# Pairing adjacency groups in a PSUM bank, with a longer ring of one-hots, in a graph network's first aggregation

## The chip, the core and the metric

One core of one Trainium2 chip runs the whole kernel. The metric is the device time of one execution in microseconds, without the profiler; lower is better. Three runs of the kernel before gave 1637.73, 1641.89 and 1642.34 us.

## What is computed

A graph layer over 6250 nodes of 256 features and 100000 edges sorted by destination, then a mixture of experts, each with its residual:

```python
h = _gcn_conv(layernorm(x), W1, row, col, n_nodes)     # sum over edges (and a self loop) of xl[row] * norm
h = relu(_batchnorm(h, g1, b1))
h = _gcn_conv(h, W2, row, col, n_nodes)
x = x + relu(_batchnorm(h, g2, b2) + res)
H = gelu(layernorm(x) @ fW1 + fb1)                     # 1024 wide
probs = softmax(H @ Wg + bg); e = argmax(probs)
x = x + probs[e] * (H @ Wd[e] + bd[e])
```

Each convolution sums, for every node, the rows of its neighbours with weights from the degrees. That sum over edges is the aggregation, done twice: over 256 features before W1 and over 256 after W2.

## The kernel before

The nodes form 49 blocks of 128. For most destination blocks (29 in the first aggregation, 30 in the second) the sum is a dense product: a matrix of edge counts, 128 destinations by 6250 sources, times the table of all nodes' rows, as 49 matmuls of 128 x 128 by 128 x 512 (high and low half of the 256 features side by side), which add up in one PSUM bank (`t_main`, L1267). The other blocks are gathered: POOL fetches the source rows of 17 x 128 edges per block by indirect DMA (`p_main`, L1335), in batches of six, six and five, into six slots, and PE sums them with one-hots of the destinations (L1216). A slot comes free when PE has used it.

**The counts are built in the first aggregation** while the dense products run, block by block, kept in three slots of SBUF (`m.adj`), and stored to DRAM for the second aggregation, which loads them back. A block of 128 destinations takes 26 windows of five nodes, three windows a group, so nine groups (`GPB`). For a window DVE makes two one-hots from the sorted edges (`one_hots`): `oh_r` says which of 128 rows, `oh_k` which of the columns; counts of three nodes are packed into one fp32 number, in three bytes of it. PE multiplies them (`build_group`, L993 and L994): the three windows of a group touch 245 columns and overlap, so there are five short products a group. ACT copies the 245 packed columns of PSUM out as 735 bytes turned into fp16 (`keep_built`, L1010; the block's last group has only eight nodes and takes two small copies, L1012). DVE then adds the self loops to the diagonal in four pieces a block (`self_loops`, L1022), and SP stores each piece (L1372).

**The rings.** The one-hots have four slots (`OHR`): DVE waits before group n until group n - 4 is built. The packed counts have three PSUM banks, one group each: PE waits before group n until ACT has copied group n - 3 (`s_adj`).

**The order is written by hand.** In step i of the first aggregation PE runs the dense products of one block; at every fourth of the 49 it builds one group of the next block (nine a step, `AHEAD`), at the 6th, 22nd and 38th it takes a batch of gathered rows, at the 12th it transposes the block of the step before (`turn_dense`, L1228), at the 20th finished gathered blocks (L1235). ACT and DVE walk through 14 spots a step. ACT's first is `a_dense_lo` (L1294): it scales the low half of the block just finished into `tmp_d`; then its copies stand at the spots 0, 1, 3, 4, 6, 7, 9, 10, 12, with `a_out` (L1302) at the 4th. DVE makes the one-hots of the groups at the same spots, each followed by a self loop piece where one is due (`loops_after`), the gathered one-hots (L1081) at 0, 4 and 9, and at spot 6 `v_dense_out` (L1088), which adds the high half to `tmp_d`; PE's transposes wait for that. A step starts only when its block has all four self loop pieces.

**The opening** (0 to 118 us) finds each node's first edge, normalises, builds the first block. DVE's first instructions fill the unused rows 96 to 127 of the one-hot rings with constants (L554 to L557), before anything else of the opening that DVE does.

Of the kernel before, what the change touches and what calls it, by code (L numbers as in the profile page):

```python
# [19 lines left out]
ACT = mybir.ActivationFunctionType  # L20
# [19 lines left out]
KEYS = ROLES * WIN * NT // PACK  # L40
NWIN = -(-P // WIN)
GPB = -(-NWIN // ROLES)
STEPS = 14
SPOTS = (0, 1, 3, 4, 6, 7, 9, 10, 12)
AHEAD = len(SPOTS)
DENSE = (29, 30)
LAG = (3, 1)
NADJ = max(DENSE)
# [207 lines left out]
def prepare(nc, m, a):  # L256
# [33 lines left out]
    take = Place(m, m.work)  # L290
# [18 lines left out]
    assert take.next <= m.work + 8192  # L309
# [238 lines left out]
    def vector(dve):  # L548
# [3 lines left out]
        dve.memset(src_i[FULL:P, :], 0).then_inc(s_pad, 1)  # L552
        dve.memset(m.x[:, NT - 1, :], 0.0).then_inc(s_xtail, 1)
        dve.memset(m.agg.oh_r[96:P, :, :, :], 1.0)  # L554
        dve.memset(m.agg.oh_k[96:P, :, :, NT:], BASEONE)
        dve.memset(m.agg.oh_k[96:P, :, 0, 0:NT], BASEONE)
        dve.memset(m.agg.oh_k[96:P, :, 1:, 0:NT], 0.0)  # L557
        dve.memset(ones16[:, :], 1.0)
        dve.memset(m.ones[:, :], 1.0)
        link(dve.memset(first[:, NT:NT + 1], float(NE)))  # L560
# [213 lines left out]
def groups_of(step):  # L774

    if step < 0:
        return range(0)
    return range(min(GPB + AHEAD * step, GPB * NADJ), min(GPB + AHEAD * (step + 1), GPB * NADJ))


PIECES = ((0, 30, 1), (30, 75, 4), (75, 105, 6), (105, P, GPB - 1))
NPIECE = len(PIECES)
QUARTERS = (12, 24, 36)
assert len(QUARTERS) == NPIECE - 1
# [17 lines left out]
def aggregate_tensors(m):  # L802

    a = Names()
    take = Place(m, m.work)
    m.oh_g, m.tmp_d = take("oh_g", [P, GOR, BT, P], F16), take("tmp_d", [P, 2, C], F32)
    x_at = take.next
    a.oh_r, a.oh_k = take("oh_r", [P, OHR, ROLES, P], F16), take("oh_k", [P, OHR, ROLES, 3 * NT], F16)
# [9 lines left out]
    a.tmp = m.tmp_d  # L818
# [148 lines left out]
def one_hots(dve, m, n):  # L967

    a = m.agg
    k, g = ORDER[n // GPB], n % GPB  # L970
    some = slice(0, P - 1)
    if n >= OHR:
        dve.wait_ge(a.s_build, n - OHR + 1)
    for i in windows_of(g):
        half, j, _ = window(i)
        w, (c0, c1) = 2 * (k - NBUILT) + half, span(i)
        dve.tensor_scalar(a.oh_r[some, n % OHR, i % ROLES, :], m.iota_r[some, :], m.keyrem[some, 1, j, w:w + 1], None, ALU.is_equal)  # L977
        last = dve.tensor_scalar(a.oh_k[some, n % OHR, i % ROLES, 0:c1 - c0], m.iota_k[some, c0:c1], m.keyrem[some, 0, j, w:w + 1],  # L978
                                 m.keyrem[some, 2, j, w:w + 1], ALU.is_equal, ALU.mult)
    last.then_inc(a.s_oh, 1)  # L980


def build_group(pe, m, n):

    a, g = m.agg, n % GPB
    pe.wait_ge(a.s_oh, n + 1)
    if n >= 3:
        pe.wait_ge(a.s_adj, n - 2)
    bank, made = m.ps[:, n % 3, :], 0
    for i in windows_of(g):  # L990
        rows, keys, (c0, c1) = a.oh_r[:, n % OHR, i % ROLES, :], a.oh_k[:, n % OHR, i % ROLES, :], span(i)
        if made > c0:
            pe.matmul(bank[:, c0:made], rows, keys[:, 0:made - c0], start=False, stop=True)  # L993
        last = pe.matmul(bank[:, made:c1], rows, keys[:, made - c0:c1 - c0], start=True, stop=i == windows_of(g)[-1])  # L994
        made = c1
    last.then_inc(a.s_build, 1)


def keep_built(act, m, n):

    a = m.agg
    q, g = divmod(n, GPB)
    if g == 0 and q >= 3:
        act.wait_ge(a.s_kept[q % 3], 16 * NPIECE * (q // 3))
    act.wait_ge(a.s_build, n + 1)
    counts = m.ps[:, n % 3, 0:KEYS].bitcast(U8).rearrange("r (g c k) -> r g k c", c=NT, k=4)
    d0 = ROLES * WIN * g
    whole, rest = divmod(min(ROLES * WIN, P - d0), PACK)
# [7 lines left out]
def self_loops(dve, m, q, piece):  # L1016

    a = m.agg
    d0, d1, last = PIECES[piece]
    dve.wait_ge(a.s_adj, GPB * q + last + 1)  # L1020
    diag = m.adj[:, q % 3, d0:d1, ORDER[q]]
    dve.tensor_tensor(diag, diag, m.id16[:, d0:d1], ALU.add).then_inc(a.s_loop, 1)  # L1022

# [1 line left out]
def loops_after(dve, m, n):  # L1025

    q, g = divmod(n, GPB)
    if g == 0 and q > 1:
        self_loops(dve, m, q - 1, 2)
    if g == 2 and q > 1:  # L1030
        self_loops(dve, m, q - 1, 3)
    if g in (4, 7):
        self_loops(dve, m, q, (4, 7).index(g))


def aggregate(nc, m, args, second, table, agg, dis, lead=None):
# [48 lines left out]
    def v_dense_out(dve, i):  # L1085
        b = p.dense[i]
        dve.wait_ge(a.s_dhi, blk0 + i + 1)
        dve.scalar_tensor_tensor(m.tmp_d[:, i % 2, :], m.ps[:, 3 + i % 2, 0:C], dis[:, b:b + 1], m.tmp_d[:, i % 2, :],  # L1088
                                 ALU.mult, ALU.add).then_inc(a.s_dev, 1)

    def v_gather_out(dve, g):
# [43 lines left out]
    def v_again(dve):  # L1135
# [29 lines left out]
        def each(it):  # L1165
# [54 lines left out]
    def turn_dense(pe, b):  # L1220
# [52 lines left out]
    def t_again(pe):  # L1273

        def each(it):
# [20 lines left out]
    def a_gather_lo(act, g):
        act.wait_ge(a.s_gused, bat0 + PT * (g + 1))
# [1339 lines left out]
```

## Time and profile before

| | us |
|---|---|
| median of three runs | 1641.89 (1637.73 to 1642.34) |
| span of the profiled execution, first to last instruction | 1907.0 |
| opening | 0 to 118 |
| first aggregation, 29 steps | 118 to 710 |
| linear layers | 710 to 878 |
| second aggregation, 30 steps | 878 to 1400 |
| experts and routing | 1400 to 1907 |

The profiled execution's own time is its span; what lies around it isn't given apart. It is 265 us longer than the median of the runs, which are taken without the profiler. Spans and waits below are those of the profiled execution. Busy time of an engine is the time in its instructions; PE's matmuls overlap, so their starts tell more than their durations. A wait has the engine and line that waited, and what ended the wait: an instruction, "remote" (a signal whose sender isn't found), or "issue" (nothing that the profile shows).

### The profile page before, as it was taken

Reading aid. Unit: us, or ns where it says so; the run is one execution under the profiler, and the core shown is the slowest. Engines: PE = TensorE matmul, PEld = TensorE weight load, DVE = VectorE, ACT = ScalarE, POOL = GpSimd, SP = SyncE. Lnnn points to the kernel's source line nnn. Section 1 sums busy time; section 2 is a strip of 40 time slices with the busy share of each in tenths; the row PEclk is TensorE's granted clock in tenths of the full one; section 3 lists DMA queues with packets and bytes.
Section 4 is the critical chain, followed back from the end, with each engine's and each line's share of the span. In section 5 each row is a group of like instructions: output and inputs, shape, how many; then the busy total and the mean of one; then the engine's idle time right before and its main releaser. Section 6 shows DMA issues by size and latency. Waiting matters only on the chain. (4 is left out here: it accounts for less than half of the span.)

```text
span 1907.0 us, 34432 instructions
## 1 busy us (share of the span) xinstructions
PE 1557.8 (82%) x10941; PEld 1058.3 (55%) x10942; DVE 1104.1 (58%) x3885; ACT 824.5 (43%) x1557; POOL 984.3 (52%) x1085
## 2 busy tenths in 40 slices
PE   7344989878988899897588888888977998958998
PEld 7322545444544459795255545454555665536776
DVE  8664767756766666673022333333247676767775
ACT  5432434333433345573123332222138776745665
POOL 2433566656666600155566666666312455555776
PEclk9566999989999999899699999899989999978999
DMA  9253455545555530046577888788558733349993
GB/s 330 54 196 104 162 161 182 164 156 163 174 170 160 164 111 11 0 163 203 166 243 251 287 284 292 265 281 268 181 157 282 267 140 140 138 179 240 276 282 88
DMA packets 206713, 359.14 MB, mean 188 GB/s; under 512 B 30484, under 2 KB 132959, under 8 KB 206312
## 3 DMA queue, kind: packets, MB, share of 16 engines
q1 hardware_dynamic: 154072, 223.72, 35.8%
q0 software_dynamic: 44432, 126.17, 21.1%
q10 hardware_dynamic: 8064, 7.46, 1.8%
q8 instruction: 75, 1.23, 0.3%
q14 instruction: 70, 0.57, 0.1%
HBM read 228.46 MB, written 129.72 MB: 188 GB/s over the span
## 5 line engine op out<-in xcount | busy, mean ns | idle before, releaser
L1335 POOL DMA_INDIRECT grows<-table_dram,gsrc x663 | 643.4, 971 | 432.1 <-issue 188.6
L1267 PE MATMUL ps<-table,adj 128*128 128x512 f16 x2891 | 747.2, 397 | 47.4 <-issue 42.6
L1267 PEld LDWEIGHTS ps<-table,adj 128*128 128x128 f16 x2891 | 392.0, 144 | 257.2 <-issue 95.3
L977 DVE TENSOR_SCALAR oh_r<-iota_r,keyrem 127x128 f16<-127x128 f16 x780 | 206.5, 268 | 135.6 <-PE ps L994 68.5
L1010 ACT ACTIVATE adj<-ps 128x735 f16<-128x735 uint8 (+1 forms) x270 | 190.1, 749 | 205.7 <-PE ps L994 133.4
L978 DVE TENSOR_SCALAR oh_k<-iota_k,keyrem 127x98 f16<-127x98 f16 (+1 forms) x780 | 251.1, 325 | 0.0
L1088 DVE SCALAR_TENSOR_TENSOR tmp_d<-ps,roots,tmp_d 128x256 f32<-128x256 f32 x30 | 14.5, 484 | 294.5 <-ACT tmp_d L1294 201.9
L1216 PE MATMUL ps<-grows,oh_g 128*128 128x512 f16 x663 | 165.1, 384 | 0.9 <-DMA grows<-table_dram,gsrc 0.9
L994 PE MATMUL ps<-oh_k,oh_r 128*128 128x98 f16 x780 | 91.3, 203 | 85.9 <-issue 33.5
L2557 PE MATMUL ps<-wd,h_hi 128*128 x896 | 152.0, 275 | 10.7 <-DVE h_lo L2604 10.7
L994 PEld LDWEIGHTS ps<-oh_k,oh_r 128*128 128x128 f16 x780 | 71.9, 101 | 124.4 <-issue 75.9
L2557 PE MATMUL ps<-wd,h_lo 128*128 x448 | 122.8, 274 | 0.0
L1294 ACT ACTIVATE tmp_d<-ps,roots 128x256 f32<-128x256 f32 x30 | 14.2, 474 | 247.8 <-remote 185.8
L1081 DVE TENSOR_SCALAR oh_g<-iota_r,gloc 128x128 f16<-128x128 f16 x663 | 120.5, 271 | 0.3 <-DVE cv_raw L942 0.2
L1216 PEld LDWEIGHTS ps<-grows,oh_g 128*128 128x128 f16 x663 | 65.7, 99 | 79.3 <-issue 5.8
L2195 PE MATMUL ps<-q_xt_hi,fw_parts 128*128 128x512 f16 (+1 forms) x416 | 103.7, 371 | 4.8 <-DVE wg L1787 3.1
L2334 DVE SCALAR_TENSOR_TENSOR q_h_lo<-q_hf,beta,q_h_hi 128x512 f16<-128x512 f32 (+1 forms) x104 | 74.9, 720 | 53.1 <-ACT q_h_hi L2274 37.1
L2263 ACT ACTIVATE q_hf<-ps,b1f,unscale 128x512 f32<-128x512 f32 (+1 forms) x104 | 78.4, 754 | 59.5 <-PE ps L2195 56.5
L2537 POOL DMA_INDIRECT out<-out_rows,token x56 | 75.9, 1355 | 46.5 <-POOL out_rows L2534 40.7
L2557 PEld LDWEIGHTS ps<-wd,h_hi 128*128 128x128 f16 x896 | 84.4, 98 | 27.5 <-issue 11.0
L1302 ACT ACTIVATE agg<-ps 128x256 f32<-128x256 f32 x98 | 38.1, 389 | 140.1 <-remote 70.9
L1294 ACT ACTIVATE tmp_d<-ps,disA 128x256 f32<-128x256 f32 x29 | 13.8, 475 | 179.3 <-remote 162.4
(419 smaller groups left out, 2985.5 us busy)
## 6 DMA issues: line engine op xcount, KB each, us to landing
kept<-sorted_h SPq DMA_DIRECT2D x224, 128.0 KB
adj_dram<-adj SPq DMA_DIRECT2D x60, 367.5 KB
adj<-adj_dram SPq DMA_DIRECT2D x56, 367.5 KB
adj_dram<-adj SPq DMA_DIRECT2D x30, 551.2 KB
cv_raw<-fwd SPq DMA_DIRECT2D x64, 256.0 KB
adj<-adj_dram SPq DMA_DIRECT2D x28, 551.2 KB
table_dram<-table SPq DMA_DIRECT2D x13, 896.0 KB, 4.1
grows<-table_dram,gsrc POOLq DMA_INDIRECT x663
```

Of the source, the lines that this page charges most:

```text
L977: dve.tensor_scalar(a.oh_r[some, n % OHR, i % ROLES, :], m.iota_r[some, :], m.keyrem[some, 1, j, w:w + 1], None, ALU.is_equal)
L978: last = dve.tensor_scalar(a.oh_k[some, n % OHR, i % ROLES, 0:c1 - c0], m.iota_k[some, c0:c1], m.keyrem[some, 0, j, w:w + 1], m.keyrem[som ...
L994: last = pe.matmul(bank[:, made:c1], rows, keys[:, made - c0:c1 - c0], start=True, stop=i == windows_of(g)[-1])
L1010: last = act.activation(to(0, whole, PACK), counts[:, 0:whole, 0:PACK, :], ACT.Copy)
L1081: last = dve.tensor_scalar(m.oh_g[:, n % GOR, j, :], m.iota_r[:, :], m.gloc[:, g, part * BT + j:part * BT + j + 1], None, ALU.is_equal)
L1216: last = pe.matmul(acc, m.oh_g[:, n % GOR, j, :], m.grows[:, n % GR, j, :], start=False, stop=part == PT - 1 and j == PARTS[part] - 1)
L1267: last = pe.matmul(acc, adj[:, :, c], table[:, c, :], start=c == 0, stop=c == NT - 1)
L1335: pool.indirect_dma_start(m.grows[:, n % GR, j, :], None, m.table_dram, bass.IndirectOffsetOnAxis(ap=m.gsrc[:, g, part * BT + j:part * BT ...
L2195: last = pe.matmul(m.ps[:, c % UB, 0:wide], m.w1[:, 2 * k + half, w, at:at + P], x[:, i % 2, k, 0:wide], start=q == 0 and k == 0, stop=q = ...
L2263: act.activation(hf[:, c % HFR, 0:wide], m.ps[:, c % UB, 0:wide], ACT.Gelu, bias=m.b1f[:, h:h + 1], scale=m.unscale[:, 0:1]).then_inc(s_ge ...
L2537: pool.indirect_dma_start(a.out, bass.IndirectOffsetOnAxis(ap=token[:, q:q + 1], axis=0), outt[:, q % HB, :], None, bounds_check=N - 1, oo ...
L2557: last = pe.matmul(acc, h[:, q % HB, c, :], w[:, c // 2, half, c % 2, :], start=False, stop=h is h_lo and c == KH - 1)
```

## The change

Two groups share one bank (a unit): 490 columns side by side, and ACT copies them in one instruction of up to 1470 bytes; a block has five units, the last of a single group. PE asks for a free bank once a unit (`unit_of`), ACT's signal `s_adj` counts units. The one-hot ring has seven slots and moves to another place in SBUF; `oh_k` is stored without gaps, 343 columns a slot. The first four steps build ten groups instead of nine (`EXTRA`), so that from then on the building is four groups further ahead. The pieces of the self loops end at unit borders and stand in DVE's order behind the groups 1, 3, 5 and 7 instead of 0, 2, 4 and 7. `tmp_d` and the opening's scratch move in SBUF. The products for a group stay as they were but for a stop flag. The diff's core:

```diff
+UNIT = 2
+UPB = -(-GPB // UNIT)
+UNITS = 3
+KEY_AT = (0, 2 * NT, 5 * NT)
+KEY_COLS = 7 * NT
-SPOTS = (0, 1, 3, 4, 6, 7, 9, 10, 12)
-AHEAD = len(SPOTS)
+SPOTS = (0, 1, 3, 4, 6, 7, 9, 10, 12, 13)
+AHEAD = GPB
+EXTRA = 4
-OHR = 4
+OHR = 7
...
-        dve.memset(m.agg.oh_k[96:P, :, :, NT:], BASEONE)
-        dve.memset(m.agg.oh_k[96:P, :, 0, 0:NT], BASEONE)
-        dve.memset(m.agg.oh_k[96:P, :, 1:, 0:NT], 0.0)
+        dve.memset(m.agg.oh_k[96:P, :, KEY_AT[0]:KEY_AT[1]], BASEONE)
+        for role in (1, 2):
+            dve.memset(m.agg.oh_k[96:P, :, KEY_AT[role]:KEY_AT[role] + NT], 0.0)
+        dve.memset(m.agg.oh_k[96:P, :, KEY_AT[1] + NT:KEY_AT[2]], BASEONE)
+        dve.memset(m.agg.oh_k[96:P, :, KEY_AT[2] + NT:KEY_COLS], BASEONE)
...
-    return range(min(GPB + AHEAD * step, GPB * NADJ), min(GPB + AHEAD * (step + 1), GPB * NADJ))
-PIECES = ((0, 30, 1), (30, 75, 4), (75, 105, 6), (105, P, GPB - 1))
+    start = lambda k: min(GPB + AHEAD * k + min(k, EXTRA), GPB * NADJ)
+    return range(start(step), start(step + 1))
+PIECES = ((0, 30, 0), (30, 60, 1), (60, 90, 2), (90, P, UPB - 1))
...
+def unit_of(n):
+    q, g = divmod(n, GPB)
+    return UPB * q + g // UNIT, g % UNIT == 0, g % UNIT == UNIT - 1 or g == GPB - 1
...
     pe.wait_ge(a.s_oh, n + 1)
-    if n >= 3:
-        pe.wait_ge(a.s_adj, n - 2)
-    bank, made = m.ps[:, n % 3, :], 0
+    if opens and unit >= UNITS:
+        pe.wait_ge(a.s_adj, unit - UNITS + 1)
+    bank, made = m.ps[:, unit % UNITS, g % UNIT * KEYS:(g % UNIT + 1) * KEYS], 0
...
+    if not closes:
+        return
+    g0 = g - g % UNIT
-    if g == 0 and q >= 3:
+    if g0 == 0 and q >= 3:
         act.wait_ge(a.s_kept[q % 3], 16 * NPIECE * (q // 3))
...
-    dve.wait_ge(a.s_adj, GPB * q + last + 1)
+    dve.wait_ge(a.s_adj, UPB * q + last + 1)
...
-    if g == 0 and q > 1:
-        self_loops(dve, m, q - 1, 2)
-    if g == 2 and q > 1:
-        self_loops(dve, m, q - 1, 3)
-    if g in (4, 7):
-        self_loops(dve, m, q, (4, 7).index(g))
+    if g in (1, 3) and q > 1:
+        self_loops(dve, m, q - 1, 2 + (1, 3).index(g))
+    if g in (5, 7):
+        self_loops(dve, m, q, (5, 7).index(g))
```

## Rows read from the trace of the kernel before

**Rows 1.** Window of the first aggregation: busy us (count) of PE, PEld, DVE, ACT, POOL; clock; DMA.
```profile
180.00:710.00 530.00, 457.21 (x2960) 276.14 (x2958) 372.54 (x1894) 203.10 (x366) 294.24 (x306) 0.96 0.50 161
```

**Rows 2.** Dense products of both aggregations: ns min/median/max, first and last start in us.
```profile
L1267 PE MATMUL ps<-table,adj x1421: 376/379/645, 118.0 to 709.2; 128*128 128x512 f16 x178
...
L1267 PE MATMUL ps<-table,adj x1470: 376/379/643, 877.5 to 1397.1; 128*128 128x512 f16 x184
```

**Rows 3.** Timeline, a step without gathers: start, us, instruction, count, [idle before <-releaser].
```profile
184.69 1.06 PE L1267 MATMUL ps<-table,adj 128*128 128x512 f16 x4
...
185.76 1.06 PE L1267 MATMUL ps<-table,adj 128*128 128x512 f16 x4
...
193.39 3.87 PE L1267 MATMUL ps<-table,adj 128*128 128x512 f16 x17
...
197.26 1.06 PE L1267 MATMUL ps<-table,adj 128*128 128x512 f16 x4
...
197.30 0.47 ACT L1294 ACTIVATE tmp_d<-ps,disA 128x256 f32<-128x256 f32 x1 [3.15 <-PE ps L1267]
```

**Rows 4.** Timeline, the start of a step with gathers.
```profile
292.99 1.06 PE L1267 MATMUL ps<-table,adj 128*128 128x512 f16 x4
...
296.42 0.47 ACT L1294 ACTIVATE tmp_d<-ps,disA 128x256 f32<-128x256 f32 x1 [6.17 <-remote]
...
297.72 0.20 PE L994 MATMUL ps<-oh_k,oh_r 128*128 128x98 f16 x1 [0.26 <-ACT adj L1010]
...
298.28 0.30 DVE L1022 TENSOR_TENSOR adj<-adj,id 128x30 f16<-128x30 f16 x1 [0.40 <-ACT adj L1010]
298.41 0.47 DVE L1088 SCALAR_TENSOR_TENSOR tmp_d<-ps,disA,tmp_d 128x256 f32<-128x256 f32 x1
...
298.94 0.44 PE L1228 MATMUL ps<-id,tmp_d 128*128 128x128 f32 x2 [0.90 <-DVE tmp_d L1088]
```

**Rows 5.** Timeline of PE in a step during a long run of gathers.
```profile
268.16 1.06 PE L1267 MATMUL ps<-table,adj 128*128 128x512 f16 x4
...
274.76 0.20 PE L994 MATMUL ps<-oh_k,oh_r 128*128 128x98 f16 x1 [1.90 <-issue]
...
276.89 0.18 PE L994 MATMUL ps<-oh_k,oh_r 128*128 128x49 f16 x1 [1.90 <-issue]
...
309.83 1.06 PE L1267 MATMUL ps<-table,adj 128*128 128x512 f16 x4
```

**Rows 6.** Waits from 180 to 710 us: us in total, times, longest.
```profile
DVE oh_r L977 <- PE ps L994: 68.5, 34, 8.5
...
PE ps L994 <- issue: 26.4, 28, 1.9
...
PE ps L1228 <- DVE tmp_d L1088: 15.3, 19, 1.1
...
PE ps L994 <- ACT adj L1010: 8.3, 13, 2.2
```

**Rows 7.** Groups by form: ACT's copies; count, busy us, mean ns, idle before.
```profile
L1010 ACT ACTIVATE adj<-ps 128x735 f16<-128x735 uint8 x240 | 179.8, 788 | 200.2 <-PE ps L994 132.1 <-remote 37.9 <-issue 29.5
...
L1010 ACT ACTIVATE adj<-ps 128x294 f16<-128x294 uint8 x30 | 12.9, 431 | 5.5 <-remote 4.2 <-PE ps L994 1.3
```

**Rows 8.** The DMA queue's waits of SP: us in total, times, longest.
```profile
SPq L1372 <- DVE adj L1022: 428.2, 87, 26.1
```

**Rows 9.** Timeline of DVE in the opening.
```profile
4.00 1.34 DVE L554 MEMSET oh_r<- 32x1536 f16 x1 [0.38 <-issue]
5.53 1.04 DVE L555 MEMSET oh_k<- 32x1176 f16 x1 [0.20 <-issue]
```

**Rows 10.** Waits from 0 to 30 us.
```profile
PE ps L486 <- DVE above L577: 13.4, 1, 13.4
```

**Rows 11.** Timeline of POOL, the first and last of a run of twelve gathers.
```profile
644.37 0.95 POOL L1335 DMA_INDIRECT grows<-table_dram,gsrc  x1 [1.53 <-PE ps L1216]
...
658.28 0.96 POOL L1335 DMA_INDIRECT grows<-table_dram,gsrc  x1 [0.30 <-issue]
```

More of the change, by code:

```diff
@@ L54 @@
 WB = P // HALF * WJ
-OHR = 4
+OHR = 7
+RING_AT = 6144
 TPG = 17
@@ L289, in prepare @@
     assert take.next <= m.r2
-    take = Place(m, m.work)
+    take = Place(m, m.work - KI * NSB * 24)
     nodes, nodeh = take("nodes", [P, NT], F32), take("nodeh", [P, NT], F32)
@@ L308, in prepare @@
     shift, gain = take("t1_shift", [P, NT], F32), take("t1_gain", [P, NT], F32)
-    assert take.next <= m.work + 8192
+    assert take.next <= m.work + RING_AT
     S = m.short_sem
@@ L788 @@
 assert all(groups_of(i).stop <= GPB * (PLACE[i] + 3) for i in range(DENSE[0]))
+assert all(len(groups_of(i)) <= len(SPOTS) for i in range(DENSE[0]))
 def window(w):
@@ L805, in aggregate_tensors @@
     take = Place(m, m.work)
-    m.oh_g, m.tmp_d = take("oh_g", [P, GOR, BT, P], F16), take("tmp_d", [P, 2, C], F32)
+    m.oh_g, tmp_d2 = take("oh_g", [P, GOR, BT, P], F16), take("tmp_d2", [P, 2, C], F32)
     x_at = take.next
-    a.oh_r, a.oh_k = take("oh_r", [P, OHR, ROLES, P], F16), take("oh_k", [P, OHR, ROLES, 3 * NT], F16)
+    m.tmp_d = (m.at("tmp_d1", m.work - KI * NSB * 24, [P, 2, C], F32), tmp_d2)
+    take = Place(m, m.work + RING_AT)
+    a.oh_r, a.oh_k = take("oh_r", [P, OHR, ROLES, P], F16), take("oh_k", [P, OHR, KEY_COLS], F16)
     take = Place(m, m.r5 + PARTR * 2048)
@@ L817, in aggregate_tensors @@
     a.first, a.sel, a.pick = take("x_first", [P, NT], F32), take("x_sel", [P, NT], F32), take("x_pick", [P, NT], F32)
-    a.tmp = m.tmp_d
     assert take.next <= m.r5 + PACK * WJ * WP * 4
@@ L977, in one_hots @@
         dve.tensor_scalar(a.oh_r[some, n % OHR, i % ROLES, :], m.iota_r[some, :], m.keyrem[some, 1, j, w:w + 1], None, ALU.is_equal)
-        last = dve.tensor_scalar(a.oh_k[some, n % OHR, i % ROLES, 0:c1 - c0], m.iota_k[some, c0:c1], m.keyrem[some, 0, j, w:w + 1],
+        at = KEY_AT[i % ROLES]
+        last = dve.tensor_scalar(a.oh_k[some, n % OHR, at:at + c1 - c0], m.iota_k[some, c0:c1], m.keyrem[some, 0, j, w:w + 1],
                                  m.keyrem[some, 2, j, w:w + 1], ALU.is_equal, ALU.mult)
     last.then_inc(a.s_oh, 1)
+def unit_of(n):
+    q, g = divmod(n, GPB)
+    return UPB * q + g // UNIT, g % UNIT == 0, g % UNIT == UNIT - 1 or g == GPB - 1
 def build_group(pe, m, n):
     a, g = m.agg, n % GPB
+    unit, opens, closes = unit_of(n)
     pe.wait_ge(a.s_oh, n + 1)
-    if n >= 3:
-        pe.wait_ge(a.s_adj, n - 2)
-    bank, made = m.ps[:, n % 3, :], 0
+    if opens and unit >= UNITS:
+        pe.wait_ge(a.s_adj, unit - UNITS + 1)
+    bank, made = m.ps[:, unit % UNITS, g % UNIT * KEYS:(g % UNIT + 1) * KEYS], 0
     for i in windows_of(g):
-        rows, keys, (c0, c1) = a.oh_r[:, n % OHR, i % ROLES, :], a.oh_k[:, n % OHR, i % ROLES, :], span(i)
+        at, (c0, c1) = KEY_AT[i % ROLES], span(i)
+        rows, keys = a.oh_r[:, n % OHR, i % ROLES, :], a.oh_k[:, n % OHR, at:at + c1 - c0]
         if made > c0:
-            pe.matmul(bank[:, c0:made], rows, keys[:, 0:made - c0], start=False, stop=True)
-        last = pe.matmul(bank[:, made:c1], rows, keys[:, made - c0:c1 - c0], start=True, stop=i == windows_of(g)[-1])
+            pe.matmul(bank[:, c0:made], rows, keys[:, 0:made - c0], start=False, stop=False)
+        last = pe.matmul(bank[:, made:c1], rows, keys[:, made - c0:c1 - c0], start=opens and made == 0,
+                         stop=closes and i == windows_of(g)[-1])
         made = c1
@@ L1002, in keep_built @@
     q, g = divmod(n, GPB)
-    if g == 0 and q >= 3:
+    unit, _, closes = unit_of(n)
+    if not closes:
+        return
+    g0 = g - g % UNIT
+    if g0 == 0 and q >= 3:
         act.wait_ge(a.s_kept[q % 3], 16 * NPIECE * (q // 3))
     act.wait_ge(a.s_build, n + 1)
-    counts = m.ps[:, n % 3, 0:KEYS].bitcast(U8).rearrange("r (g c k) -> r g k c", c=NT, k=4)
-    d0 = ROLES * WIN * g
-    whole, rest = divmod(min(ROLES * WIN, P - d0), PACK)
+    d0 = ROLES * WIN * g0
+    nodes = min(UNIT * ROLES * WIN, P - d0)
+    whole, rest = divmod(nodes, PACK)
+    counts = m.ps[:, unit % UNITS, 0:UNIT * KEYS].bitcast(U8).rearrange("r (g c k) -> r g k c", c=NT, k=4)
     to = lambda at, wide, k: m.adj[:, q % 3, d0 + at:d0 + at + wide * k, :].rearrange("r (g k) c -> r g k c", k=k)
@@ L1027, in loops_after @@
     q, g = divmod(n, GPB)
-    if g == 0 and q > 1:
-        self_loops(dve, m, q - 1, 2)
-    if g == 2 and q > 1:
-        self_loops(dve, m, q - 1, 3)
-    if g in (4, 7):
-        self_loops(dve, m, q, (4, 7).index(g))
+    if g in (1, 3) and q > 1:
+        self_loops(dve, m, q - 1, 2 + (1, 3).index(g))
+    if g in (5, 7):
+        self_loops(dve, m, q, (5, 7).index(g))
 def aggregate(nc, m, args, second, table, agg, dis, lead=None):
     a = m.agg
+    tmp_d = m.tmp_d[second]
     p = Plan(second)
@@ L1087, in v_dense_out @@
         dve.wait_ge(a.s_dhi, blk0 + i + 1)
-        dve.scalar_tensor_tensor(m.tmp_d[:, i % 2, :], m.ps[:, 3 + i % 2, 0:C], dis[:, b:b + 1], m.tmp_d[:, i % 2, :],
+        dve.scalar_tensor_tensor(tmp_d[:, i % 2, :], m.ps[:, 3 + i % 2, 0:C], dis[:, b:b + 1], tmp_d[:, i % 2, :],
                                  ALU.mult, ALU.add).then_inc(a.s_dev, 1)
@@ L1192, in each @@
             dve.wait_ge(a.x_mm, it + 1)
-            link(dve.tensor_scalar(a.tmp[:, 0, :], m.ps[:, 3, C:2 * C], a.dis[:, 0:1], None, ALU.mult), 18)
-            link(dve.scalar_tensor_tensor(a.tmp[:, 0, :], m.ps[:, 3, 0:C], a.dis[:, 0:1], a.tmp[:, 0, :], ALU.mult, ALU.add), 19)
+            link(dve.tensor_scalar(tmp_d[:, 0, :], m.ps[:, 3, C:2 * C], a.dis[:, 0:1], None, ALU.mult), 18)
+            link(dve.scalar_tensor_tensor(tmp_d[:, 0, :], m.ps[:, 3, 0:C], a.dis[:, 0:1], tmp_d[:, 0, :], ALU.mult, ALU.add), 19)
             dve.sem_inc(a.x_tmp, 1)
@@ L1227, in turn_dense @@
         for h in range(KC):
-            last = pe.transpose(m.ps[:, 7, h * P:(h + 1) * P], m.tmp_d[:, b % 2, h * P:(h + 1) * P], m.id32[:, :])
+            last = pe.transpose(m.ps[:, 7, h * P:(h + 1) * P], tmp_d[:, b % 2, h * P:(h + 1) * P], m.id32[:, :])
         last.then_inc(a.s_dtp, 1)
@@ L1286, in each @@
             for h in range(KC):
-                last = pe.transpose(m.ps[:, 7, h * P:(h + 1) * P], a.tmp[:, 0, h * P:(h + 1) * P], m.id32[:, :])
+                last = pe.transpose(m.ps[:, 7, h * P:(h + 1) * P], tmp_d[:, 0, h * P:(h + 1) * P], m.id32[:, :])
             last.then_inc(a.x_tp, 1)
@@ L1293, in a_dense_lo @@
         act.wait_ge(a.s_dense, blk0 + i + 1)
-        act.activation(m.tmp_d[:, i % 2, :], m.ps[:, 3 + i % 2, C:2 * C], ACT.Copy, scale=dis[:, b:b + 1]).then_inc(a.s_dhi, 1)
+        act.activation(tmp_d[:, i % 2, :], m.ps[:, 3 + i % 2, C:2 * C], ACT.Copy, scale=dis[:, b:b + 1]).then_inc(a.s_dhi, 1)
     def a_gather_lo(act, g):
```

## Prediction

> **What bounds the kernel now.** I read the window of the first aggregation first, then the dense products' first and last starts, two steps of the timeline, the waits of the first aggregation, and the queue rows. The change lies in the first aggregation (118 to 710 us), where PE is busy about 86% of 180 to 710, DVE 70% and ACT 38% [rows 1]. So PE sets that stage, and only time in which PE stands still can be won; DVE, ACT and POOL have room.
>
> How much does PE stand still? The 29 steps take from 118.0 to 709.2 us, 591 us [rows 2]. A step in which no gathered row is used runs from 184.69 to 197.26, 12.57 us [rows 3]: 49 dense products at (3.87 - 0.38) / 16 = 0.218 us, nine built groups, two transposes, no gap worth naming. 29 x 12.57 = 365 us; the gathers add 340 + 20 products at 0.218 us, 78 us, and 20 pairs of transposes some 5 us. That is 448 us of PE work, so PE idles 591 - 448 = 143 us. The second aggregation, which builds nothing, tells the same: 30 x 49 + 323 + 19 products and 49 pairs of transposes make about 407 us, the span from 877.5 to 1397.1 is 520 [rows 2], so 113 us are lost with nobody building.
>
> What kind of idle time is it? In the step without gathers ACT's first read of the finished block starts 0.04 us after the last dense product is followed by the next step (197.30 against 197.26) [rows 3]. In a step with gathers it starts at 296.42, though the next step began at 292.99 [rows 4]: PE's signal comes 3.4 us late. And while POOL issues many gathers without a pause, PE's matmuls come 2.1 us apart, marked "issue", that is, waiting for nothing [rows 5]. Both occur only when POOL issues gathers, in both aggregations.
>
> The profiled execution has a span of 1907.0 us, the median of the runs is 1641.89 us: 265 us less without the profiler. The excess of PE in the two stages with gathers is 143 + 113 = 256 us. The other 795 us (1907 - 591 - 520) hold no such idle time. I conclude, and this is an inference from two sums, that most of what PE loses beside the gathers is lost only while it is profiled. If the other 795 us shrink without the profiler by nothing, all 256 must be gone (and 9 more); if they shrink by 10% (an estimate set as a bound), 265 - 80 = 185 of 256 are gone, and 28% is left. I take **a share of 0.1 left**, between 0 and 0.28.
>
> **The change, part by part, first on the trace's own clock.**
>
> *Ring of seven and the order of the self loops.* DVE may write one-hots up to seven groups ahead of PE instead of four. But each self loop stands in DVE's queue behind one group's one-hots and waits for a copy: before, for one three groups back; after, for a pair whose last group lies four or five back. So the lead grows by about one group, not by three. What is queued behind these waits on DVE is the output of the finished block (L1088), and for that PE's transposes wait (L1228). Before, the fifth group's one-hots of a step waited for the first build of the same step, then a loop for ACT's copy: ACT read at 296.42, DVE wrote only at 298.41, PE transposed at 298.94 after 0.9 us idle [rows 4]. After, those one-hots are ready before the step ends, and DVE can follow ACT by its 0.47 us. The wait of L1228, 15.3 us in 19 places [rows 6], goes: **-15.3**. DVE's own wait for builds, 68.5 us [rows 6], shrinks too, but it is off the path. What is late next is the read by ACT itself: the transposes can't start before 296.42 + 0.47 + 0.53 = 297.4, and PE without its two stalls of 0.90 and 0.26 us [rows 4] would come there at 297.8, so 0.4 us of cover is left.
>
> *Two groups in a bank, one copy.* PE now asks for a free bank once per pair, and the copy that frees it belongs to a pair that closed five groups earlier; before, to a group three earlier. At 1.07 us a group (four dense products and one build, 184.69 to 185.76 [rows 3]) the cover grows from 3.2 - 0.79 = 2.4 us to 5.35 - 1.38 = 4.0 us. The wait that the trace puts down to ACT at L994, 8.3 us in 13 places [rows 6], goes: **-8.3**. Another 26.4 us at L994 stand as "issue" [rows 6]; they may be late signals for either semaphore (won) or starvation (not won): between 0 and 26.4, I take 13: **-13**. ACT's copies: 735 bytes take 788 ns and 294 take 431 or so, hence 0.81 ns an element and 0.19 us fixed [rows 7]; 1470 take 0.79 + 735 x 0.00081 = 1.38 us. 120 fixed parts, 23 us of ACT, go; ACT was busy 38% and this is worth 0 on the path.
>
> The Trainium skill speaks against this merge (Perfetto Trace Analysis, Optimizing Scalar/DVE Operations): where Scalar isn't saturated but causes bubbles elsewhere, breaking instructions up may let work finish sooner. ACT is unsaturated here, and by that rule the pair's copy would come later and the 8.3 us would stay or grow; the sum of what goes would be 28 instead of 37 us. The cover just worked out, 4.0 us from rows, speaks for 37.
>
> *Products.* Their number and widths are the same (two per five nodes in both; only the stop flag and the place in the bank differ): 0.
>
> *Four groups ahead (EXTRA).* Steps 0 to 3 build ten groups, the last step five. PE's work is the same in sum. A block is now complete about half a step before its dense products begin. In the trace PE stood at a step's first build now and then, and this is within the 13 us above. SP's four stores of a block wait for the self loops; SP waits there 428 us in all [rows 8], and the stores of a block come about half a step earlier with it, while ACT asks for their slot (its wait for the stores ahead of a block's first copy) earlier by as much: 0. POOL's gathers are not moved.
>
> *The opening.* DVE fills the spare rows of the rings before anything else: 1536 elements in 1.34 us and 1176 in 1.04, 0.88 ns an element [rows 9]. oh_r grows from 1536 to 2688 (+1.0 us), oh_k from 1764 to 2401 in two more instructions (+0.6). PE's first product waits for DVE there (13.4 us [rows 10]), so **+1.6 us** lie on the path, profiled or not.
>
> Sum on the trace's clock: -15.3 - 8.3 - 13 + 1.6 = -35, so a span of about 1872, with bounds from -22 to -48.
>
> **From there to the time.** The waits that go are all of the kind that hangs on late signals of PE: in the step without gathers, with the same ring of four and the same three banks, none is there [rows 3]. So in a plain run they are worth their share: 0.1 x 36.6 = 3.7 us, at most 0.28 x 50 = 14, at least 0. 1641.9 - 3.7 + 1.6 = 1639.8: **1640 us**.
>
> **Rivals.**
> - *Part of the lateness is the chip's own.* If the time that the profiler adds lies more in the opening, the linear layers and the experts than I allow, a share of 0.3 to 0.6 remains: 36.6 x 0.3 to 50 x 0.6, 11 to 30 us less, 1613 to 1632 with the opening's 1.6. For it: late signals of PE are on the trace, and nothing there proves that the profiler makes them. Against it: the two sums, 265 and 256.
> - *All of it is real.* Then the whole 35 to 48 us come: 1594 to 1607. Against it: the 265 us would have to come out of stages whose waits are ordinary.
> - *Gather runs merge (slower).* POOL starts a gather each 13.91 / 11 = 1.265 us [rows 11] and, after the first 34, issued ahead, needs (340 - 34) / 26 x 1.265 = 14.9 us a step; it pauses because it waits for PE to free a slot. A PE that stalls less frees slots sooner, so POOL issues 11 or 12 in a row, as in 644.37 to 658.28, and then PE is starved: the step from 268.16 to 292.99 holds such a run and takes 24.8 us, the next one 16.8 [rows 5]; against the 18 or so of a step in between I put a run at 6.5 us. On POOL's timeline I count five such runs, the last of them the one quoted. It decides from six more runs on (6 x 6.5 = 39 against 37 saved); with all 22 or so further pairs of batches merged (54 batches left, 27 pairs, five of them merged already) it is 143 - 35 = +108 on the trace, and in a plain run at a share of 0.1, +11: 1653.
> - *The change doesn't do what it says*: the loops' waits hold DVE to its old lead. Then 1642 to 1644, within the forecast's own range.
>
> **How the numbers follow.** About 0.3% (5 us) is what a measurement of this kernel can tell from no change. The forecast, 1637 to 1646: 0.44. Part real: 0.28. All real: 0.10. Slower by merged runs: 0.18. So faster 0.38, same 0.44, slower 0.18. The range leaves out most of the case in which all is real and the tail of the slower one, and takes in the others: 1610 to 1652; the forecast's own range is 1637 to 1646.
>
> **What would show it.** On the trace after: the wait of L1228 for DVE in 180 to 710 near zero, L1088 within 0.6 us of L1294; no wait of L994 for ACT; 150 copies, the wide ones of 1.38 us; the opening memset of 2.3 us. Runs of 11 or more gathers, and matmuls 2.1 us apart in them, as before or more often. The span falls by 20 to 50 us or not at all if runs merge, and the time by less than 5. I am wrong if the time falls as the span does (then signals are late in plain runs too), or if the steps without gathers change their length.

## The result

The changed kernel takes 1645.38 us (median of eight runs, 1642.74 to 1647.93) against 1640.97 for the kernel before (also of eight): a ratio of 1.0025, with a 95% interval of 1.0015 to 1.0035. It is 4.4 us slower. The forecast was 1640, a gain of 2; the direction is wrong, and the change is clear of the noise, though small (the prediction had called 0.3% no change).

The execution behind [rows 1 to 11] was a disturbed one: the same kernel, profiled once more, has a span of 1640.6 us. So the trace of after is held against this second trace ("before, again") below, and against the rows shown ahead only where these are named.

The span of after, from its page:

```profile
span 1640.6 us, 34193 instructions
```

Windows of the first aggregation (columns as in [rows 1]), first before, again:

```profile
118.00:180.00 62.00, 62.00 (x444) 40.82 (x443) 56.01 (x293) 32.39 (x53) 47.06 (x50) 1.00 0.71 227
180.00:540.00 360.00, 360.00 (x2509) 230.60 (x2508) 314.79 (x1623) 183.54 (x312) 273.09 (x286) 1.00 0.65 208
```

and after:

```profile
118.00:180.00 62.00, 62.00 (x463) 40.77 (x462) 60.44 (x320) 31.98 (x38) 47.07 (x50) 0.99 0.75 245
180.00:540.00 360.00, 360.00 (x2506) 230.83 (x2504) 313.48 (x1618) 169.14 (x220) 272.69 (x285) 1.00 0.65 206
```

PE is busy 422.00 of 422.00 us in both kernels. No wait is left to win in the steps: PE stands still neither for a bank nor for a one-hot nor for an output. The dense products (as in [rows 2]; ns min/median/max, first and last start), before, again:

```profile
L1267 PE MATMUL ps<-table,adj x2891: 379/379/634, 110.5 to 1154.6; 128*128 128x512 f16 x193
```

and after:

```profile
L1293 PE MATMUL ps<-table,adj x2891: 379/379/634, 114.7 to 1156.0; 128*128 128x512 f16 x193
```

The first product starts 4.2 us later. **The loss lies ahead of the first aggregation**, in the opening. The two traced executions themselves have the same span, above all because the second aggregation, whose order the change leaves alone, took 424.4 us in the one of after and 428.1 in the other (422.6 to 428.1 in the eleven later traces, from its first dense product to its last). So this pair doesn't show that the delay arrives in the time; the medians and the table of the experiments do.

In the steps the change does what it says. The start of a step with gathers in after (answers to [rows 4]):

```profile
201.13 1.06 PE L1293 MATMUL ps<-table,adj 128*128 128x512 f16 x4
...
205.85 0.42 PE L1254 MATMUL ps<-id,tmp_d 128*128 128x128 f32 x2
...
201.16 0.47 ACT L1320 ACTIVATE tmp_d<-ps,disA 128x256 f32<-128x256 f32 x1 [2.32 <-PE ps L1293]
202.39 1.40 ACT L1037 ACTIVATE adj<-ps 128x1470 f16<-128x1470 uint8 x1 [0.76 <-PE ps L1015]
...
201.66 0.48 DVE L1114 SCALAR_TENSOR_TENSOR tmp_d<-ps,disA,tmp_d 128x256 f32<-128x256 f32 x1 [0.46 <-ACT tmp_d L1320]
```

and the same step of before, again:

```profile
195.25 1.06 PE L1267 MATMUL ps<-table,adj 128*128 128x512 f16 x4
...
199.97 0.41 PE L1228 MATMUL ps<-id,tmp_d 128*128 128x128 f32 x2
...
195.29 0.47 ACT L1294 ACTIVATE tmp_d<-ps,disA 128x256 f32<-128x256 f32 x1 [3.16 <-PE ps L1267]
...
197.47 0.47 DVE L1088 SCALAR_TENSOR_TENSOR tmp_d<-ps,disA,tmp_d 128x256 f32<-128x256 f32 x1
```

DVE adds to `tmp_d` 0.50 us after ACT's start instead of 2.18, as foreseen. But PE transposes 4.72 us into the step in both: the old order had 199.97 - 197.94 = 2.0 us to spare, the new one has 3.7. The cover grew where nothing came through it.

The opening's fills in after (timeline of DVE, answers to [rows 9]):

```profile
4.24 2.30 DVE L561 MEMSET oh_r<- 32x2688 f16 x1 [0.62 <-issue]
6.63 0.63 DVE L562 MEMSET oh_k<- 32x686 f16 x1
7.28 0.71 DVE L564 MEMSET oh_k<- 32x343 f16 x2
8.08 0.63 DVE L565 MEMSET oh_k<- 32x686 f16 x1
8.73 0.34 DVE L566 MEMSET oh_k<- 32x343 f16 x1
...
13.46 1.01 DVE L586 TENSOR_SCALAR above<-iota_s,head_q 128x1280 f16<-128x1280 f16 x2
```

They last 4.61 us; the four of before 2.99 (1.34, 1.04, 0.22 and 0.39). The 1.6 us between them are what the prediction took. The thresholds start at 13.46 instead of 11.36, and `squares`, the input of the inverse roots, starts at 61.59 instead of 59.45: 2.1 us. But then it grows. Timeline of DVE and of POOL, before, again:

```profile
60.05 0.21 DVE L240 TENSOR_SCALAR roots<-rs_tmp 128x98 int32<-128x98 int32 x1
...
64.35 0.14 DVE L668 SCALAR_TENSOR_TENSOR b_f<-b_phase,b_i 20x1 f32<-20x1 int32 x1
64.52 0.15 DVE L669 TENSOR_TENSOR col<-b_f,gm 20x1 f32<-20x1 f32 x1
...
66.44 0.16 DVE L675 TENSOR_TENSOR lidx<-ps,nth 128x3 int32<-128x3 f32 x1 [1.42 <-PE ps L522]
...
66.75 2.62 DVE L681 TENSOR_TENSOR keyw<-edges,w 60x1664 f32<-60x1664 int16 x1
...
64.54 1.57 POOL L466 CAST chunkf<-edges 60x1664 f32<-60x1664 uint8 x1 [1.55 <-DMA edges<-edge_rows,win_row]
66.07 1.56 POOL L467 CAST lowf<-edges 60x1664 f32<-60x1664 uint8 x1
```

and after:

```profile
62.34 0.33 DVE L247 TENSOR_SCALAR roots<-rs_tmp 128x98 int32<-128x98 int32 x1 [0.19 <-DVE rs_tmp L246]
...
66.78 1.43 DVE L677 SCALAR_TENSOR_TENSOR b_f<-b_phase,b_i 20x1 f32<-20x1 int32 x1
68.24 1.48 DVE L678 TENSOR_TENSOR col<-b_f,gm 20x1 f32<-20x1 f32 x1
69.76 0.14 DVE L679 SCALAR_TENSOR_TENSOR b_8f<-b_8f,ps 20x1 f32<-20x1 f32 x1
...
71.50 0.16 DVE L684 TENSOR_TENSOR lidx<-ps,nth 128x3 int32<-128x3 f32 x1 [1.42 <-PE ps L529]
...
71.80 1.87 DVE L690 TENSOR_TENSOR keyw<-edges,w 60x1664 f32<-60x1664 int16 x1
...
61.73 0.93 POOL L470 DMA_INDIRECT edges<-edge_rows,win_row  x1 [0.30 <-issue]
...
66.64 1.56 POOL L473 CAST chunkf<-edges 60x1664 f32<-60x1664 uint8 x1 [1.51 <-DMA edges<-edge_rows,win_row]
68.15 1.56 POOL L474 CAST lowf<-edges 60x1664 f32<-60x1664 uint8 x1
```

Two operations on 20 numbers, 0.14 and 0.15 us before, take 1.43 and 1.48: the first ends with POOL's first cast (68.21 against 68.20), the second with the other (69.72 against 69.71). In before both were begun by 64.52, 0.02 us ahead of the first cast.

The shift of 2.1 us alone doesn't turn this order round, as the edges, and with them the casts, also come 2.1 us later. What turns it is another 0.3 us of DVE between `squares` and `b_f`, most of them at `roots`: in after it starts 0.15 us later behind `rs_tmp` and takes 0.33 us instead of 0.21, ending at 62.67, as one of POOL's issues of the edge gathers does (62.66). So `b_f` starts 0.14 us behind the first cast instead of 0.19 ahead of it. In before, again, such an issue was under way as well (59.60 to 60.53) and `roots` wasn't slowed; what decides that is open.

Now `lidx` is 5.1 us late: 2.14 at `squares`, 0.29 up to `b_f`, 1.29 and 1.33 in the two operations. In return `keyw` no longer meets a cast (1.87 instead of 2.62), so 4.3 us are left at the first table product (76.42 against 72.11) and 4.2 at the first dense product.

### The profile page after: what moved, and what is told of

It reads as the page before. It is cut to its first block and busy times, and to the rows that moved or that the text cites. A ratio compares the mean times of both kernels' runs of the same rounds, so it can differ in the third digit from the quotient of the medians.

```text
span 1640.6 us, 34193 instructions
## 1 busy us (share of the span) xinstructions
PE 1489.2 (91%) x10941; PEld 1050.4 (64%) x10942; DVE 1103.5 (67%) x3887; ACT 819.6 (50%) x1437; POOL 976.1 (59%) x1085
## 5 line engine op out<-in xcount | busy, mean ns | idle before, releaser
L1293 PE MATMUL ps<-table,adj 128*128 128x512 f16 x2891 | 707.1, 385 | 4.4 <-PEq L1510 4.4
L1037 ACT ACTIVATE adj<-ps 128x1470 f16<-128x1470 uint8 (+1 forms) x150 | 179.5, 1200 | 159.2 <-PE ps L1015 158.8
L2630 DVE TENSOR_TENSOR h_lo<-back,h_hi 128x1024 f16<-128x1024 f32 x56 | 69.0, 1232 | 37.6 <-ACT h_hi L2599 37.5
```

The costliest lines, as they stand in the source:

```text
L1293: last = pe.matmul(acc, adj[:, :, c], table[:, c, :], start=c == 0, stop=c == NT - 1)
```

## The experiments

Medians are over 5 executions in a_noextra and 8 to 12 in the others; each ratio is to the kernel before, timed beside them. Starts of `lidx` and of the first dense product are from its trace; "steps" runs from that product to the start of the last one of the 29th step.

| kernel | median us | ratio (95%) | lidx | dense | steps |
|---|---|---|---|---|---|
| b_again: before, again | 1639.76 | 0.9995 (0.9986 to 1.0004) | 66.44 | 110.52 | 447.5 |
| after | 1645.38 | 1.0025 (1.0015 to 1.0035) | 71.50 | 114.74 | 448.6 |
| a_noextra | 1646.80 | 1.0041 (1.0027 to 1.0054) | 71.16 | 114.40 | 448.6 |
| a_ring4 | 1643.15 | 1.0019 (1.0010 to 1.0029) | 68.73 | 112.04 | 448.5 |
| a_fills | 1641.30 | 1.0006 (0.9997 to 1.0015) | 64.41 | 110.25 | 448.5 |
| a_unit1 | 1644.56 | 1.0028 (1.0018 to 1.0039) | 70.86 | 114.10 | 448.3 |
| a_castact | 1641.77 | 1.0006 (0.9998 to 1.0015) | 68.60 | 112.62 | 447.7 |
| b_dose | 1644.87 | 1.0021 (1.0012 to 1.0029) | 71.77 | 115.09 | 448.1 |
| b_best | 1638.35 | 0.9988 (0.9979 to 0.9996) | 64.62 | 108.90 | 447.8 |
| b_best2 | 1638.80 | 0.9990 (0.9980 to 0.9999) | 63.50 | 108.95 | 448.2 |
| a_best | 1638.20 | 0.9991 (0.9981 to 1.0000) | 63.51 | 108.52 | 448.4 |

The time follows the start of the first dense product: what a row's median has over that of the kernel before timed beside it, and what its first dense product has over 110.52, agree within 1.1 us in ten of the eleven rows, and within 2.3 in a_noextra.

**b_again**, the kernel before without an edit, for a second trace of what the prediction rests on.

> The kernel before, once more, for a second trace. Theory 1 (the 265 us of the first trace came from that one execution): span near 1640, dense steps with gathers of 15 to 16.7 us, ACT's first read 0.4 us after the last dense product in every step, no matmuls 2 us apart. Theory 2 (they come whenever this kernel is profiled): span near 1900 again, signals of PE 2 to 5 us late. Time within 0.2% of 1641 by both.

The span is 1640.6 us, and this profiled execution itself took 1642.71 us, like the runs without the profiler. So the profiler alone doesn't lengthen it; the 1907.0 us belonged to that one execution. What disturbed it stays open. In all eleven later traces the steps of the first aggregation take 447.5 to 448.6 us; in the disturbed one they took 591.

**a_noextra, a_ring4, a_fills**: one part of the change undone in each.

```diff
-EXTRA = 4
+EXTRA = 0
```

> The changed kernel without the four groups ahead (nine groups in every step). Opening theory (the longer fill of the rings on DVE is what costs): no change against the changed kernel, ratio to before 1.002 to 1.003. Building-ahead theory (ten groups in the first steps make DVE late there, and PE gets nothing back later): 1 to 3 us less than the changed kernel, ratio 1.000 to 1.002.

```diff
-OHR = 7
+OHR = 4
```

> The changed kernel with four one-hot slots, so with a short fill, pairs and the four groups ahead kept. Opening theory: first dense product 2 us earlier than in the changed kernel, ratio 0.999 to 1.001 (1638 to 1642). Building-ahead theory: still 1 to 3 us over before. If the ring of seven is what keeps PE busy, steps of over 15.2 us without a third batch, waits of PE at the builds, and a ratio over 1.003.

In a_fills the fills leave the head of DVE's list (the old lines, which go, are left out):

```diff
+        dve.memset(m.agg.oh_r[96:P, :, :, :], 1.0)
         dve.wait_ge(s_hist, 1)
...
+        dve.memset(m.agg.oh_k[96:P, :, KEY_AT[0]:KEY_AT[1]], BASEONE)
...
+        dve.memset(m.agg.oh_k[96:P, :, KEY_AT[2] + NT:KEY_COLS], BASEONE)
         for q in range(EARLY, len(SEARCH)):
             counted(q)
```

> The changed kernel with the fills of the one-hot rings moved behind the first thresholds, to two places where DVE stands idle (2.8 us ahead of the histogram's copy, 3.1 us ahead of the later counts). Opening theory: thresholds at about 8.8 instead of 13.5 us, the first dense product 3 to 5 us earlier, ratio 0.9990 to 1.0005 (1639 to 1642) or better. Building-ahead theory: 4 us earlier at the first dense product all the same, but the stage is longer by 1 to 3 us than that of before.

Building ahead isn't the cost: without it the time doesn't fall (1.4 us more by the medians, the intervals overlap; 1.0041 lies above what either theory gave). The ring is worth nothing in the steps (448.5 against 448.6), but a ring of four has a shorter fill, and its opening is 2.7 us shorter than in after.

Even so a_ring4 missed the 0.999 to 1.001 of the opening theory: 1.0019. Its thresholds start at 10.54, 0.8 us ahead of those of before, and yet `lidx` is 2.3 us behind, because the two small operations start behind the first cast here too:

```profile
64.09 1.35 DVE L677 SCALAR_TENSOR_TENSOR b_f<-b_phase,b_i 20x1 f32<-20x1 int32 x1
65.48 1.48 DVE L678 TENSOR_TENSOR col<-b_f,gm 20x1 f32<-20x1 f32 x1
...
63.88 1.56 POOL L473 CAST chunkf<-edges 60x1664 f32<-60x1664 uint8 x1 [1.44 <-DMA edges<-edge_rows,win_row]
```

So it isn't the length of the fills alone that costs, but whether DVE comes to these operations before POOL's first cast or after it. With the fills put where DVE waits anyway it comes before (`col` at 62.49, the cast at 64.52), and 1.0006 is left, no difference from before. Timeline of a_fills:

```profile
64.72 3.10 DVE L690 TENSOR_TENSOR keyw<-edges,w 60x1664 f32<-60x1664 int16 x1
67.75 3.41 DVE L700 TENSOR_SCALAR x_sb<-x_sb,t_gain,t_shift 128x256 f32<-128x256 f32 x6
...
64.52 1.56 POOL L473 CAST chunkf<-edges 60x1664 f32<-60x1664 uint8 x1 [1.48 <-DMA edges<-edge_rows,win_row]
66.03 3.22 POOL L474 CAST lowf<-edges 60x1664 f32<-60x1664 uint8 x1
```

DVE comes 2.4 us earlier than in before (`squares` at 57.02), yet the first table product only 0.2: now `keyw` stands still behind the first cast, the second cast behind `keyw` (3.22 instead of 1.56), and the first of the normalisations behind that cast (all six 3.41; 2.02 in after). The casts start when the edges land, so DVE's lead is lost at them. That called for runs that separate the delay from the collision.

**b_dose**: the kernel before with two more fills, and nothing of the change.

```diff
         dve.memset(m.agg.oh_k[96:P, :, 1:, 0:NT], 0.0)
+        dve.memset(m.agg.oh_r[64:96, :, :, :], 1.0)
+        dve.memset(m.agg.oh_k[64:96, :, :, NT:], BASEONE)
```

> The kernel before with two more fills of DVE in the opening, on partitions 64 to 95 of the two rings (the same shapes as its own two largest, 1.34 and 1.04 us in its trace), and nothing else of the change. The fills write values that the one-hots overwrite later. Theory one (the loss is the opening: the fills move DVE's chain, and DVE then meets POOL's two casts): the thresholds start at 11.36 + 2.4 = 13.7, the two 20x1 operations with both operands in SBUF (0.14 and 0.15 us in the trace of before) take over 1 us each, lidx comes some 4.5 to 5.5 us later (66.44 to about 71.5), the first dense product 3.5 to 4.5 us later, and the time is the changed kernel's or thereabouts: ratio 1.002 to 1.003 to before. Theory two (the fill alone is the loss, and the slow 20x1 operations belong to the changed kernel): lidx and the first dense product 2.4 us later, ratio 1.0015. Theory three (the opening is absorbed, and the loss is in the steps with paired copies): ratio 1.000.

```profile
67.08 1.41 DVE L670 SCALAR_TENSOR_TENSOR b_f<-b_phase,b_i 20x1 f32<-20x1 int32 x1
68.52 1.48 DVE L671 TENSOR_TENSOR col<-b_f,gm 20x1 f32<-20x1 f32 x1
...
66.91 1.56 POOL L466 CAST chunkf<-edges 60x1664 f32<-60x1664 uint8 x1 [1.49 <-DMA edges<-edge_rows,win_row]
68.43 1.56 POOL L467 CAST lowf<-edges 60x1664 f32<-60x1664 uint8 x1
```

Theory one. The timelines of DVE and POOL show the same two slow operations in the kernel before: 2.4 us of fills make 5.3 at `lidx`, 4.6 at the first dense product and 4.1 in the time (1644.87 against 1640.80 of the kernel before). A loss of the change's size is reproduced without the change.

**a_castact**: the changed kernel, fills in place, with POOL's two casts moved to ACT.

```diff
         act.wait_ge(s_shift, 1)
         normalise(0)
+        act.wait_ge(s_edges, 16 * WJ)
+        act.activation(chunkf[:, :, :], bytes_of(edges[:, :, :])[:, :, :, 1], ACT.Copy).then_inc(s_lowf, 1)
+        act.activation(lowf[:, :, :], bytes_of(edges[:, :, :])[:, :, :, 0], ACT.Copy).then_inc(s_lowf, 1)
...
-        pool.wait_ge(s_edges, 16 * WJ)
-        pool.tensor_copy(chunkf[:, :, :], bytes_of(edges[:, :, :])[:, :, :, 1]).then_inc(s_lowf, 1)
-        pool.tensor_copy(lowf[:, :, :], bytes_of(edges[:, :, :])[:, :, :, 0]).then_inc(s_lowf, 1)
```

> The changed kernel with the two casts of the edge words (chunkf, lowf: 1.56 us each on POOL) moved to ACT, behind its first normalisation, where it idles for some 4 us. The fills stay where the change has them. Theory one (DVE's operations with two operands in SBUF stand still while POOL's casts run): the two 20x1 operations fall from 1.43 and 1.48 to 0.14 and 0.15 us, lidx comes 2.7 us earlier than in the changed kernel (71.50 to about 68.8), the first dense product 2 to 2.7 us earlier, ratio to before 1.0005 to 1.0015. Theory two (the two operations are late for another reason, such as POOL's gathers or PE): they stay above 1 us, ratio 1.0025. Theory three (ACT has no room for the two casts, and they push its table casts): lidx earlier, the first dense product not, ratio 1.0025.

```profile
66.51 0.14 DVE L677 SCALAR_TENSOR_TENSOR b_f<-b_phase,b_i 20x1 f32<-20x1 int32 x1
66.68 0.15 DVE L678 TENSOR_TENSOR col<-b_f,gm 20x1 f32<-20x1 f32 x1
...
67.66 1.57 ACT L402 ACTIVATE chunkf<-edges 60x1664 f32<-60x1664 uint8 x1
69.14 1.57 ACT L403 ACTIVATE lowf<-edges 60x1664 f32<-60x1664 uint8 x1
```

Theory one again: 0.14 and 0.15 us, `lidx` 2.9 us and the first dense product 2.1 us earlier than in after, and the ratio falls from 1.0025 to 1.0006. It was POOL's casts that made them slow.

**a_unit1**: one group to a bank again, the rest of the change left in.

```diff
-UNIT = 2
+UNIT = 1
...
-PIECES = ((0, 30, 0), (30, 60, 1), (60, 90, 2), (90, P, UPB - 1))
+PIECES = ((0, 30, 1), (30, 60, 3), (60, 90, 5), (90, P, GPB - 1))
```

> The changed kernel with one group to a bank instead of two (each group copied by itself, 788 ns, nine copies and rests to a step instead of five), the ring of seven, the schedule of four groups ahead and the opening's fills left in. Theory one (PE is busy all through the steps and never waits for ACT in an undisturbed execution, so pairing the copies is worth nothing): first 29 dense steps 448.4 to 448.9 us, ratio to before 1.002 to 1.003 as with pairing. Theory two (pairing saves PE's waits for a free bank or ACT's time, and hides part of the opening's loss): 1 to 8 us longer in the first aggregation, ratio 1.003 to 1.007. Theory three (the longer copies of 1.38 us hold up the dense read-outs, so pairing costs time): shorter by 1 to 3 us, ratio 1.000 to 1.002.

1.0028 without pairs, 1.0025 with them, the intervals one on the other, the steps 0.3 us apart: pairing is worth nothing that these runs can tell, in either direction.

**b_best, b_best2 and a_best**: both mends of the opening (fills at DVE's waits, casts on ACT) in the kernel before, twice, and in the changed one; their edits are those of a_fills and a_castact.

> The kernel before with the ring fills moved to DVE's two waits at the histogram and at the last search (2.5 and 3.1 us idle in its trace) and the two casts moved to ACT; no pairing, ring of four. Theory one (opening bound by DVE's chain, which the fills and the casts lengthen): lidx at about 64.4 and keyw 1.75 us instead of 2.62, so the first table product 2 to 3 us earlier than 72.11, the first dense product at 107.5 to 109 (110.52 in before), ratio 0.998 to 0.999, faster than both kernels. Theory two (the fills alone were shown to gain nothing at the first dense product in the changed kernel, since another chain is late there; the casts on ACT push its table casts by 3 us): first dense product within 0.5 us of 110.5, ratio 1.000.

> The changed kernel with both mends of the opening: the ring fills at DVE's two waits and the two casts on ACT. All of the change's own parts (pairs, ring of seven, four groups ahead, two products per five nodes) are in. Theory one (the change does nothing of worth in the steps, and its loss was the opening alone): first dense product at 108.9 +- 0.7 us as in the kernel before with the same two mends, first aggregation within 1 us of that kernel's 447.8, ratio to before 0.998 to 1.000, not distinguishable from it. Theory two (freed of its opening the change gains in the steps): 3 us or more faster than the kernel before with the mends, ratio below 0.997. Theory three (its steps cost something of their own): 2 us or more slower than that kernel, ratio above 1.0005.

> The kernel before with the same two mends of the opening, once more, on the same chip as the changed kernel with them. All theories: ratio to before 0.998 to 1.000 (0.9988 at the first look), first dense product at 108.9 us within 0.5; its distance from the changed kernel with the mends decides between the theories of that run.

Timeline of DVE in b_best:

```profile
64.93 1.87 DVE L681 TENSOR_TENSOR keyw<-edges,w 60x1664 f32<-60x1664 int16 x1
...
70.48 2.02 DVE L686 TENSOR_TENSOR table<-x_sb,table 128x1792 f16<-128x1792 f32 x1 [0.88 <-ACT table L414]
```

Both are a little faster than before, some 2 us (the interval of a_best reaches 1.0000), and the same as each other: 1638.35 and 1638.80 against 1638.20. With equal openings the change as a whole is worth nothing that these runs can tell, to within some 1.5 us. The opening gains 1.6 to 2.0 us and no more, though `lidx` comes 1.8 to 2.9 us earlier, because ACT, with the casts, is now late: DVE waits 0.88 us for its first table cast, 1.69 in a_best.

## Why the prediction was wrong

**What was right.** That a plain run holds almost none of what PE lost in [rows 2 to 5]; the share left is 0, the lower end of the 0 to 0.28 given. The sum of PE's work in the 29 steps, 448 us: the later traces take 447.5 to 448.6. The parts of the change: 150 copies, the wide ones 1.395 us (1.38 worked out), the long fill 2.30 us, 1.6 us more of fills, DVE's output within 0.6 us of ACT's from the fifth block on, four groups ahead worth 0 (a_noextra). That the products are worth 0 fits the steps' length, but no run takes it apart (the diff alters their start flag as well as the stop flag).

**What failed.** Two terms of the last sum, -3.7 + 1.6 = -2.1: the waits that go measured 0 instead of -3.7, and the opening 4.2 instead of +1.6. Together they are 6.3 of the 6.5 us between the forecast and the +4.4 measured. Either one put right would have turned the sign (0 + 1.6, or -3.7 + 4.2), only both give the size. That 1645.38 lies within the 1637 to 1646 given as the forecast's own range is luck: it got there by a loss that the sum doesn't hold.

*"+1.6 us lie on the path."* The term was mis-sized. The fills' own durations were right, but 2.1 us arrived at `squares`, 5.1 at `lidx` and 4.2 at the first dense product. I had priced the delay as a shift of everything behind it. What a shift moves DVE's operations into was not asked. The trace at hand couldn't have answered it, though. There DVE was late, and the casts were over 5 us before the small operations (rows of the execution of 1907.0 us):

```profile
65.70 1.56 POOL L467 CAST lowf<-edges 60x1664 f32<-60x1664 uint8 x1
...
72.55 0.14 DVE L668 SCALAR_TENSOR_TENSOR b_f<-b_phase,b_i 20x1 f32<-20x1 int32 x1
```

Only in before, again, do they stand 0.02 us apart.

*"Lost only while it is profiled"*, the inference from two sums, 265 and 256. The loss was indeed foreign to plain runs. Its cause was not the profiler: b_again, profiled, took 1642.71 us. And that the two sums came so near each other was in part luck. Held against before, again, the two aggregations had lost 144 and 91 us, 235 and not 256; of the rest 24 lay behind the last dense product, in the experts and routing, and 7.5 in the opening, which the prediction had taken to be free of it. The rows came from one execution that was not typical, and the 16% between its span and the median said so.

*"-15.3 - 8.3 - 13", taken at 0.1: 3.7 us.* Measured 0, the larger of the two errors. In the windows of before, again, PE is busy 422.00 of 422.00 us, so no wait is there to take away.

*The Trainium skill's rule against the merge* (Perfetto Trace Analysis, Optimizing Scalar/DVE Operations), weighed at 37 against 28 us: no run here decides it, as PE waits for ACT's copies neither with the pairs of after nor with the single ones of before, again.

*Rivals.* "Gather runs merge" held that eleven gathers in a row starve PE. Waits of POOL from 180 to 540 us in before, again (us in total, times, longest):

```profile
POOL grows L1335 <- issue: 86.3, 283, 0.3
POOL grows L1335 <- PE ps L1216: 0.9, 3, 0.3
```

POOL hardly ever pauses; it issues the gathers almost without a break, and PE doesn't stand still for a moment. So the 6.5 us a run, taken from the disturbed trace, was no price of merged runs. "Part real" and "all real" fall with the trace that carried them. None of the rivals named the opening, where the difference lies.

**What stays open.** What disturbed the execution of 1907.0 us, and whether the change would help in another such one: no run here shows it. Nor is it known how often `b_f` comes behind the cast in the kernel before: of its undisturbed executions one was traced, and there 0.19 us decided.

## What to carry to other kernels

Hold the span of the profiled execution against the median of the runs first; where they differ by 16%, the trace shows another execution than the one that is timed, and its waits have no price until a second trace has them too. A delay on a path that sets the end is not only added: look, in a typical trace, at what the neighbouring engines do in the time into which it moves the work behind it. Where two such things stand 0.02 us apart, as here, 0.3 us from elsewhere decides which comes first. Constants that are needed late don't belong ahead of everything else, but in a wait that the engine has anyway.

## What the runs showed of the hardware

DVE operations with two tensors in SBUF stood still while a cast of POOL ran, however small they were. Where `b_f` began behind the first cast (after, a_noextra, a_ring4, a_unit1, b_dose), 20 numbers took 1.35 to 1.43 us, and `col` 1.48, to the cast's end within 0.02 us; where it began ahead of it (before, again, and a_fills), 0.14 and 0.15. `keyw` waited in the same way (2.62 and 3.10 us instead of 1.87). Others ran freely beside the first cast: `b_8f` with one input (L676, at 66.71 in after, 0.14 us) and, in before, again, the one that took an operand from PSUM (L670, at 64.70, 0.14 us). The first of the six normalisations of a_fills (one tensor, two columns of scalars) waited too: 1.65 us, the others 0.39 to 0.53. It went the other way as well: POOL's cast took 3.22 us instead of 1.56 behind `keyw`. On ACT the same casts, 1.57 to 1.59 us each, did no such thing: in b_best they run from 63.83 to 66.89, and `keyw`, beside them, takes 1.87 us.

The Trainium skill states the rule (SBUF — State Buffer, "SBUF: two separate sides"): DVE and GpSimd share a pair of ports under an exclusive lock. A DVE operation needs it in a perf mode that uses both ports, or, against a GpSimd operation that reads SBUF, when it has two inputs in SBUF; whoever starts first holds it for the whole instruction. The traces agree for the operations with two inputs, in before, again and after as in a_fills; in which mode the normalisation ran, no run here shows.

An issue of POOL's indirect DMA did something like it: in eight of the eleven later traces `roots` took 0.33 to 0.35 us and ended within 0.02 us of such an issue's end; in the other three it took 0.21.
